# Key stacks from ScalarE's masked copies inside the first expert layer, and GpSimd without weight splits between the layers

## The chip, the cores and the metric

One Trainium2 chip; the program runs on one of its cores. The metric is the device time of one execution, in microseconds (us). Before the change it is 463.54 us, the median of 3 runs (463.34 to 464.06).

## The reference

Two tensors of 2 x 512 rows of 128 numbers pass through four residual steps. Cut to what matters:

```
x = x + memory_mix(ctx, layernorm(x))            # shifted rows and a small convolution
x = x + experts0(layernorm(x))                   # 8 experts, top 2, hidden size 256
x = x + attention(layernorm(x), ctx, ctx)        # 16 heads of 8, 77 keys
x = x + experts1(layernorm(x))                   # 160 experts, top 8, hidden size 64, and a shared one

# attention
q = x @ Wq.T + bq;  k = ctx @ Wk.T + bk;  v = ctx @ Wv.T + bv      # split in 16 heads
out = softmax(q k^T * 8**-0.5) v @ Wo.T + bo
```

The keys depend on ctx alone, so they can be made long before the attention begins.

## The kernel before

The program is written engine by engine, each engine's instructions in the order of the code, with semaphores between them. The order of the text is the order on the engine: nothing is scheduled later.

**Precision.** A weight or an activation in 32 bits is split in a rounded high part and the rest, and a product is three matmuls (function `three`, L1143 to L1145). GpSimd splits the weights of both expert layers (`split_part`: L477 makes the high part, L480 the low one).

**First expert layer.** Rounds 0 to 7 are the experts; each has 4 units (2 halves of the rows x 2 halves of the hidden size), so there are units 0 to 31. The code of rounds 0 and 1 (units 0 to 7) stands by itself ("the first body"), the rest is a loop of three passes over the same two rounds. Per unit TensorE makes two up products, and some units later a down product; ScalarE makes silu (L613) and the rounded hidden part (`high`, L643); VectorE makes the gate product (L868), the weighed product (L921) and the low part of the hidden values (L926). TensorE waits for the low part before the down product. GpSimd splits the weights of a round, the up part and the down part apart.

**Routing of that layer.** While units 0 to 2 run, VectorE ranks the experts for each row: two comparisons of all pairs (L874, L875), a product and a sum in 16 bits (L878, L880), a reduction, then `chosen` (L882). TensorE waits for `chosen` in `places` (L1198, L1200: one product and seven small ones), behind unit 1's up products. VectorE waits for the places (L902), forms three 16-bit parts of the weights (L906 to L909), and TensorE transposes them (L1208), behind unit 2's up products; a copy (L913) follows, and then the first `combine` (L1236), behind which all the other units stand.

**Key stacks.** `k3` holds the keys in 96 partitions per group of 4 heads. `stack_keys` on GpSimd, which runs behind the last split of the first expert layer, splits it (L515, L519), then writes for each batch 4 masked copies (L523: each head sees only its own 8 rows) and 32 rows of constants that pick the head's maximum (L527). TensorE waits for `k_stack` ahead of the first scores (L1307).

**Between the layers.** After the last down product, ScalarE and VectorE copy the two halves, TensorE turns them back (L1274), VectorE adds them, takes statistics and normalises (L795: four tiles of 128 x 128, each half); TensorE transposes (L1155), and the query products follow. VectorE's low part of the normalised rows is L809. GpSimd, behind `stack_keys`, splits rounds 0 and 1 of the second expert layer, makes the second queries' low parts (`queries1_low`, L540), clears `parts1`, and splits rounds 2 and 3. It then waits for the rows of the second expert layer.

Of the kernel before, what the change touches and what calls it, by code (L numbers as in the profile page):

```python
# [7 lines left out]
ALU = mybir.AluOpType  # L8
# [19 lines left out]

E1, INTER, TOP, ROUTED_SCALE = 160, 64, 8, 2.5

CELL = 32
# [27 lines left out]
def build_program(nc, x, ctx, conv_w, conv_b, split_in, consts_in, rows_in, bqk_in, w0_in, sel0_in, w1_in, sel1_in, out):  # L59
# [5 lines left out]
    with stack:  # L65
# [3 lines left out]
        def sem(name):  # L69
            return stack.enter_context(nc.semaphore(name))  # L70
# [152 lines left out]
        k3_ready = sem("k3_ready")  # L223
        k_stack_ready = sem("k_stack_ready")
        v_ready = sem("v_ready")
        q_psum = sem("q_psum")
# [223 lines left out]
        def _(pool):  # L450
# [31 lines left out]

            def split(s, up, down):
                def body(j):
                    for i in range(s.body):
# [6 lines left out]
                        split_part(w_hi[slot][:, up:down], w_lo[slot][:, up:down], raw[slot][:, up:down], down - up,  # L492
                                   s.down_split, r * 2)
                s.run(pool, body)

# [12 lines left out]

            def stack_keys():
                pool.wait_ge(eb_hi_ready, 2)  # L510
                pool.tensor_tensor(eb_lo[:, :], rows[0:1, EB:EB + E1], eb_hi[:, :].bitcast(F32), ALU.subtract)\
                    .then_inc(eb_lo_ready, 1)

# [4 lines left out]
                low = slice(2 * HG * D, STACK)  # L518
                step(pool.tensor_tensor(k3_part[low, :, :, :], k3[low, :, :, :], k3_part[low, :, :, :].bitcast(F32),  # L519
                                        ALU.subtract))  # L520
                for b in range(B):
                    for g in range(GROUPS):
                        step(pool.tensor_tensor(  # L523
                            k_stack[0:STACK, b, g * HG:(g + 1) * HG, :],
                            k3_part[:, g, b, :].bitcast(F32).unsqueeze(1).broadcast_to([STACK, HG, C]),
                            const[0:STACK, HMASK:HMASK + HG].unsqueeze(2).broadcast_to([STACK, HG, C]), ALU.mult))
                    pool.tensor_tensor(k_stack[STACK:P, b, :, :],  # L527
                                       const[STACK:P, HSEL:HSEL + H].unsqueeze(2).broadcast_to([P - STACK, H, C]),
                                       const[STACK:P, ONES:ONES + 1].unsqueeze(2).broadcast_to([P - STACK, H, C]), ALU.mult)\
                        .then_inc(k_stack_ready, 1)  # L530
                    pool.wait_ge(k_stack_ready, b + 1)

# [38 lines left out]

            split(s0, 2 * HID0, 3 * HID0)
            stack_keys()
            for r in range(2):
                split1(r)
            queries1_low()
            pool.wait_ge(q1_lo_ready, GROUPS)
            pool.memset(parts1[:, :, :, :], 0.0).then_inc(parts1_zeroed, 1)
# [9 lines left out]
        def _(act):  # L588
# [48 lines left out]
            act.activation(eb_hi[:, :], rows[0:1, EB:EB + E1], ACT.Copy).then_inc(eb_hi_ready, 1)  # L637

            def stream(s):
                def high(u, v):  # L640
# [4 lines left out]
                def body(j):  # L645
                    u = j * (s.body * s.per)
                    for v in range(s.body * s.per):
                        if not (known(j) and v == 0):
                            silu(s, u, v)
                        if not known(j) or v > s.ahead:  # L650
                            high(u, v - s.ahead - 1)
                s.run(act, body)
                for v in range(-s.ahead - 1, 0):
# [483 lines left out]
        def _(pe):  # L1137
# [178 lines left out]

            pe.wait_ge(k_stack_ready, B)
            pe.wait_ge(q_lo_ready, GROUPS)
# [248 lines left out]
```

## Time and profile before

| | us |
|---|---|
| median of 3 runs | 463.54 |
| the profiled execution | 463.06 |
| its span, first to last instruction | 461.3 |
| TensorE busy (matmuls) | 410.4 |
| VectorE busy | 382.0 |
| ScalarE busy | 261.0 |
| GpSimd busy | 190.5 |
| first expert layer in its steady part | about 43 to 104 |
| end of that layer to the first query product | 118.1 to 128.8 |
| attention | about 135 to 184 |
| second expert layer | from about 197 |

The profile is that of one execution. Times inside it are counted from the start of the span. An instruction's duration covers its own pipeline, so two instructions of one engine that follow each other can overlap by about 0.1 us in the rows.

### The profile page before, as it was taken

How to read it: one execution, taken by the hardware profiler on the slowest of the kernel's cores; microseconds unless marked ns; L12 is line 12 of the kernel's file. 1: busy time of each engine (PE TensorE's matmuls, PEld its weight loads, DVE VectorE, ACT ScalarE, POOL GpSimd, SP SyncE). 2: the span in 40 equal slices, each digit the busy share in tenths (PEclk: the TensorE clock that was granted, in tenths of full speed). 3: DMA queues.
4: the chain of work that ended last, by engine and by line, in shares of the span. 5: the costliest groups of instructions: out<-in, count | busy, mean ns of one | idle time of the engine just before them, and what ended most of it. 6: DMA issues, size and time to landing. Idle time of an engine off the chain costs nothing.

```text
span 461.3 us, 5801 instructions
## 1 busy us (share of the span) xinstructions
PE 410.4 (89%) x1830; PEld 289.9 (63%) x1830; DVE 382.0 (83%) x542; ACT 261.0 (57%) x403; POOL 190.5 (41%) x152
## 2 busy tenths in 40 slices
PE   0389999997477998998998999999999999999995
PEld 0387777774244434665776677777777777777773
DVE  0888988889796565866999999999999999987785
ACT  1146544443158374676664477666676666666662
POOL 3271154359937700283053444455555555500000
PEclk9959999999678599798998999999999999999999
DMA  3510121103020200001011111111111111000001
GB/s 103 199 34 1 35 66 40 35 1 97 4 88 0 69 23 2 1 0 47 3 50 49 48 50 48 50 48 50 48 46 32 27 44 51 5 4 3 2 0 46
DMA packets 11623, 17.86 MB, mean 39 GB/s; under 512 B 3892, under 2 KB 7884, under 8 KB 11596
## 3 DMA queue, kind: packets, MB, share of 16 engines
q1 hardware_dynamic: 11596, 17.53, 12.9%
q8 instruction: 13, 0.21, 0.2%
q14 instruction: 14, 0.11, 0.1%
HBM read 17.00 MB, written 0.52 MB: 38 GB/s over the span
## 4 chain that ended last, share of the span: by engine, by line
PE 74%; DVE 15%; issue 4%; ACT 4%; DMA 2%; SPq 0%; DVEq 0%; ACTq 0%
PE psum L1143 22%; PE psum L1144 19%; PE psum L1145 19%; DVE xn L795 3%; PE psum L1452 3%; PE psum L1334 2%; PE psum L1365 2%; DMA shifted<-x 2%; DVE stats L783 1%; DVE nmax L976 1%; PE psum L1307 1%; DVE h_lo L926 1%; DVE stacks L1110 1%; PE psum L1236 1%; PE psum L1343 1%
## 5 line engine op out<-in xcount | busy, mean ns | idle before, releaser
L1143 PE MATMUL psum<-xT_hi,w_hi 128*128 128x512 f32 x224 | 96.2, 429 | 1.7 <-ACT silu_out L744 1.6
L1144 PE MATMUL psum<-xT_lo,w_hi 128*128 128x512 f32 x224 | 90.3, 403 | 0.0
L1145 PE MATMUL psum<-xT_hi,w_lo 128*128 128x512 f32 x224 | 90.2, 403 | 0.0
L477 POOL TENSOR_TENSOR w_hi<-raw,const 128x512 fp32r<-128x512 f32 (+1 forms) x36 | 38.2, 1061 | 112.4 <-PE psum L1145 110.2
L1110 DVE TENSOR_TENSOR stacks<-hw,stacks 128x1024 fp32r<-128x1024 f32 x40 | 60.2, 1504 | 0.8
L1143 PEld LDWEIGHTS psum<-xT_hi,w_hi 128*128 128x128 f32 x224 | 42.9, 192 | 23.4 <-issue 9.1
L750 ACT ACTIVATE stacks<-hw 128x1024 fp32r<-128x1024 f32 x40 | 42.3, 1057 | 23.2 <-DVE hw L1104 23.2
L480 POOL TENSOR_TENSOR w_lo<-raw,w_hi 128x512 fp32r<-128x512 f32 (+1 forms) x36 | 53.8, 1494 | 2.8
L1145 PEld LDWEIGHTS psum<-xT_hi,w_lo 128*128 128x128 f32 x224 | 43.1, 193 | 10.4
L1144 PEld LDWEIGHTS psum<-xT_lo,w_hi 128*128 128x128 f32 x224 | 43.2, 193 | 7.7 <-issue 0.2
L1143 PE MATMUL psum<-stacks,h_hi 128*128 128x512 f32 x96 | 38.6, 402 | 0.6 <-DVE stacks L1110 0.6
L613 ACT ACTIVATE silu_out<-psum 128x512 f32<-128x512 f32 x32 | 19.2, 599 | 34.9 <-PE psum L1145 34.9
L1145 PE MATMUL psum<-stacks,h_lo 128*128 128x512 f32 x96 | 38.1, 397 | 0.0
L1110 DVE TENSOR_TENSOR stacks<-values_room,stacks 128x1024 fp32r<-128x1024 f32 x20 | 36.6, 1828 | 1.7 <-ACT stacks L750 1.7
L1144 PE MATMUL psum<-stacks,h_hi 128*128 128x512 f32 x96 | 37.8, 394 | 0.0
L477 POOL TENSOR_TENSOR h_hi<-raw,const 128x512 fp32r<-128x512 f32 x16 | 23.4, 1460 | 33.0 <-PE psum L1145 32.7
L744 ACT ACTIVATE silu_more<-psum 128x512 f32<-128x512 f32 x40 | 23.8, 594 | 15.6 <-PE psum L1145 15.5
L926 DVE TENSOR_TENSOR h_lo<-hw,h_hi 128x512 fp32r<-128x512 f32 x32 | 29.3, 918 | 0.0
L1110 DVE TENSOR_TENSOR par_lo<-values_room,par_hi 128x1024 fp32r<-128x1024 f32 x20 | 25.3, 1264 | 3.7 <-ACT par_hi L750 3.7
L480 POOL TENSOR_TENSOR h_lo<-raw,h_hi 128x512 fp32r<-128x512 f32 x16 | 22.4, 1400 | 1.3
L643 ACT ACTIVATE h_hi<-hw 128x512 fp32r<-128x512 f32 x32 | 20.0, 624 | 5.1 <-DVE hw L921 5.0
L691 ACT ACTIVATE gate<-psum 77x512 f32<-77x512 f32 x32 | 17.1, 591 | 8.5 <-PE psum L1365 8.3
(226 smaller groups left out, 866.3 us busy)
## 6 DMA issues: line engine op xcount, KB each, us to landing
raw<-w_in SPq DMA_DIRECT2D x20, 512.0 KB, 3.6
raw<-w_in SPq DMA_DIRECT2D x8, 384.0 KB, 3.1
par<-split_in SPq DMA_DIRECT2D x1, 801.0 KB, 6.9
sel<-sel_in SPq DMA_DIRECT2D x20, 32.0 KB, 3.4
resid<-x SPq DMA_DIRECT2D x1, 512.0 KB, 5.5
out<-resid SPq DMA_DIRECT2D x2, 256.0 KB, 2.5
shifted<-x SPq DMA_DIRECT2D x2, 128.0 KB
conv_w_sb<-conv_w SPq DMA_DIRECT2D x1, 256.0 KB, 4.7
```

Source lines behind the costliest of these rows:

```text
L477: pool.tensor_tensor(high, full, const[:, ONES:ONES + 1].broadcast_to([P, width]), ALU.mult)\
L480: pool.tensor_tensor(low, full, high.bitcast(F32), ALU.subtract).then_inc(done, 1)
L613: act.activation(silu_out[:, v % 2, :], bank[2 + v % 2], ACT.Silu).then_inc(s.silu, 1)
L643: act.activation(h_hi[v % NH][:, :], hw[:, v % 2, :], ACT.Copy).then_inc(s.hi, 1)
L691: act.activation(exps[:, i % NE, :], bank[head_bank(i)][0:C, :], ACT.Exp, scale=SCALE).then_inc(exp_done, 1)
L744: act.activation(silus[w % NSILU][:, i * HALF:(i + 1) * HALF], bank[i], ACT.Silu).then_inc(l1_silu, 1)
L750: act.activation(h1_hi[w % NH1], weighed[w % NHW], ACT.Copy).then_inc(l1_hi, 1)
L926: dve.tensor_tensor(h_lo[v % NH][:, :], hw[:, v % 2, :], h_hi[v % NH][:, :].bitcast(F32), ALU.subtract).then_inc(s.lo, 1)
L1110: dve.tensor_tensor(h1_lo[w % NH1], weighed[w % NHW], h1_hi[w % NH1].bitcast(F32), ALU.subtract)\
L1143: mm(dst, wh, rh, start=start, stop=False)
L1144: mm(dst, wh, rl, start=False, stop=False)
L1145: return mm(dst, wl, rh, start=False, stop=stop)
```

## The change

GpSimd no longer writes the masked copies of the keys. After the splits of rounds 0 and 1 of the first expert layer it runs `part_keys`: the split of `k3` and the constant rows of both batches. ScalarE writes the masked copies, one head at a time for both batches (`stack_head`), four heads behind each of units 4 to 7 of the first body. Behind the last split of that layer GpSimd makes one short row (`bias_low`), then the second queries' low parts, and only then the splits of rounds 0 and 1 of the second expert layer.

```
+FIRST_KEYS, KEYS_EACH = 4, 4
...
-            def split(s, up, down):
+            def split(s, up, down, after_first):
...
                         split_part(w_hi[slot][:, up:down], w_lo[slot][:, up:down], raw[slot][:, up:down], down - up,
                                    s.down_split, r * 2)
+                    if known(j):
+                        after_first()
                 s.run(pool, body)
...
-            def stack_keys():
-                pool.wait_ge(eb_hi_ready, 2)
-                pool.tensor_tensor(eb_lo[:, :], rows[0:1, EB:EB + E1], eb_hi[:, :].bitcast(F32), ALU.subtract)\
-                    .then_inc(eb_lo_ready, 1)
+            def part_keys():
...
-                step(pool.tensor_tensor(k3_part[low, :, :, :], k3[low, :, :, :], k3_part[low, :, :, :].bitcast(F32),
-                                        ALU.subtract))
+                pool.tensor_tensor(k3_part[low, :, :, :], k3[low, :, :, :], k3_part[low, :, :, :].bitcast(F32),
+                                   ALU.subtract).then_inc(k3_parted, 1)
+                pool.wait_ge(k3_parted, 1)
                 for b in range(B):
-                    for g in range(GROUPS):
-                        step(pool.tensor_tensor(
-                            k_stack[0:STACK, b, g * HG:(g + 1) * HG, :],
-                            k3_part[:, g, b, :].bitcast(F32).unsqueeze(1).broadcast_to([STACK, HG, C]),
-                            const[0:STACK, HMASK:HMASK + HG].unsqueeze(2).broadcast_to([STACK, HG, C]), ALU.mult))
                     pool.tensor_tensor(k_stack[STACK:P, b, :, :],
...
-                        .then_inc(k_stack_ready, 1)
-                    pool.wait_ge(k_stack_ready, b + 1)
+                        .then_inc(k_rows_ready, 1)
+                    pool.wait_ge(k_rows_ready, b + 1)
...
-            split(s0, 2 * HID0, 3 * HID0)
-            stack_keys()
+            split(s0, 2 * HID0, 3 * HID0, after_first=part_keys)
+            bias_low()
+            queries1_low()
+            pool.wait_ge(q1_lo_ready, GROUPS)
             for r in range(2):
                 split1(r)
-            queries1_low()
-            pool.wait_ge(q1_lo_ready, GROUPS)
             pool.memset(parts1[:, :, :, :], 0.0).then_inc(parts1_zeroed, 1)
...
+            def stack_head(h):
+                act.wait_ge(k3_parted, 1)
+                act.activation(k_stack[0:STACK, :, h, :], k3_part[:, h // HG, :, :].bitcast(F32), ACT.Copy,
+                               scale=const[0:STACK, HMASK + h % HG:HMASK + h % HG + 1]).then_inc(k_stack_ready, 1)
...
+                        if known(j) and v >= FIRST_KEYS:
+                            for h in range((v - FIRST_KEYS) * KEYS_EACH, (v - FIRST_KEYS + 1) * KEYS_EACH):
+                                stack_head(h)
...
-            pe.wait_ge(k_stack_ready, B)
+            pe.wait_ge(k_stack_ready, H)
+            pe.wait_ge(k_rows_ready, B)
```

On GpSimd, the place at the end of the first body: before, the splits of round 1 are followed by the loop. L311 and L328 are the loop's own instructions, and L477 behind them is the first split of round 2.

```order
L477 TENSOR_TENSOR w_hi<-raw,const 128x256 [waits l0_up_split]
L480 TENSOR_TENSOR w_lo<-raw,w_hi 128x256 [waits l0_down_split]
L311 UNCONDITIONAL_BRANCH [waits l0_down_split]
L311 ISA
L328 ISA [waits l0_loaded0]
L477 TENSOR_TENSOR w_hi<-raw,const 128x512 [waits l0_a_ready]
```

After the change the same place reads as follows (L481 and L484 are the two halves of a split, L518 and L522 the split of the keys, L526 the constant rows):

```order
L481 TENSOR_TENSOR w_hi<-raw,const 128x256 [waits l0_up_split]
L484 TENSOR_TENSOR w_lo<-raw,w_hi 128x256 [waits l0_down_split]
L518 TENSOR_TENSOR k_part<-k,const 96x616 [waits k3_ready,l0_down_split]
L522 TENSOR_TENSOR k_part<-k,k_part 32x616 [waits pool_step]
L526 TENSOR_TENSOR stacks<-const 32x1232 [waits k3_parted]
L526 TENSOR_TENSOR stacks<-const 32x1232 [waits k_rows_ready]
L315 UNCONDITIONAL_BRANCH [waits k_rows_ready]
```

Four instructions stand between the splits of round 1 and the loop, each behind a semaphore of the one ahead.

On GpSimd between the expert layers, before the change (L511 is the short row, L540 the second queries' low parts):

```order
L511 TENSOR_TENSOR eb_lo<-rows,eb_hi 1x160 [waits eb_hi_ready]
L515 TENSOR_TENSOR k_part<-k,const 96x616 [waits k3_ready]
L519 TENSOR_TENSOR k_part<-k,k_part 32x616 [waits pool_step]
L523 TENSOR_TENSOR stacks<-k_part,const 96x308 [waits pool_step] x4
L527 TENSOR_TENSOR stacks<-const 32x1232 [waits pool_step]
L523 TENSOR_TENSOR stacks<-k_part,const 96x308 [waits k_stack_ready]
L523 TENSOR_TENSOR stacks<-k_part,const 96x308 [waits pool_step] x3
...
L477 TENSOR_TENSOR w_hi<-raw,const 128x512 [waits l0_down,l1_loaded0,k_stack_ready]
L480 TENSOR_TENSOR w_lo<-raw,w_hi 128x512 [waits l1_up_split]
```

And after it:

```order
L534 TENSOR_TENSOR eb_lo<-rows,eb_hi 1x160 [waits eb_hi_ready]
L545 TENSOR_TENSOR stacks<-gated,stacks 32x512 [waits q1_full_ready,q1_hi_ready,eb_lo_ready]
L545 TENSOR_TENSOR stacks<-gated,stacks 32x512 [waits q1_full_ready,q1_hi_ready]
L545 TENSOR_TENSOR stacks<-hw,stacks 32x512 [waits q1_full_ready,q1_hi_ready] x2
L481 TENSOR_TENSOR w_hi<-raw,const 128x512 [waits l0_down,l1_loaded0,q1_lo_ready]
```

The stretch from the short row to the second queries' low parts holds nothing any more; the eight instructions of rounds 0 and 1 stand behind it, ahead of the memset and of the eight of rounds 2 and 3.

On ScalarE, units 4 and 5 of the first expert layer after the change (L618 is silu, L653 the rounded hidden part, L646 the masked copies; before, the L646 rows were not there and the others stood in the same order):

```order
L618 ACTIVATE silu_out<-psum 128x512 [waits l0_gated,l0_b_ready]
L653 ACTIVATE h_hi<-hw 128x512 [waits l0_hw]
L646 ACTIVATE stacks<-k_part,const 96x2x77 [waits k3_parted] x4
L618 ACTIVATE silu_out<-psum 128x512 [waits l0_gated,l0_b_ready]
L653 ACTIVATE h_hi<-hw 128x512 [waits l0_hw]
L646 ACTIVATE stacks<-k_part,const 96x2x77 [waits k3_parted] x4
```

Four copies stand behind each unit's pair; no table load is added.

## Rows read from the trace of the kernel before

**Rows 1.** Stretches: length, busy PE, PEld, DVE, ACT, POOL (x count), clock, DMA share, GB/s

```profile
36.00:37.00 1.00, 1.00 (x4) 0.75 (x4) 0.93 (x6) 0.11 (x1) 0.00 (x0) 0.57 0.00 0
43.00:104.00 61.00, 61.00 (x249) 44.01 (x248) 52.66 (x80) 30.34 (x54) 26.43 (x24) 1.00 0.11 33
115.00:116.00 1.00, 0.76 (x2) 0.67 (x3) 1.00 (x2) 0.00 (x0) 0.92 (x2) 0.68 0.00 0
```

**Rows 2.** Timeline of GpSimd: start, duration, instruction, [idle ahead of it <- what ended it]

```profile
31.36 1.06 POOL L480 TENSOR_TENSOR w_lo<-raw,w_hi 128x256 fp32r<-128x256 f32 x1
44.09 1.04 POOL L477 TENSOR_TENSOR w_hi<-raw,const 128x512 fp32r<-128x512 f32 x1 [11.68 <-PE psum L1145]
...
105.09 1.20 POOL L515 TENSOR_TENSOR k_part<-k,const 96x616 fp32r<-96x616 f32 x1
106.37 1.85 POOL L519 TENSOR_TENSOR k_part<-k,k_part 32x616 fp32r<-32x616 f32 x1
...
118.50 2.24 POOL L527 TENSOR_TENSOR stacks<-const 32x1232 fp32r<-32x1232 f32 x1
...
157.92 1.26 POOL L480 TENSOR_TENSOR h_lo<-raw,h_hi 128x512 fp32r<-128x512 f32 x1
```

**Rows 3.** Timeline of VectorE, the routing of the first expert layer

```profile
32.99 0.69 DVE L874 TENSOR_TENSOR turned<-lg 128x512 bf16<-128x512 f32 x1
...
34.78 0.42 DVE L880 TENSOR_TENSOR turned<-turned 128x512 bf16<-128x512 bf16 x1
...
35.96 0.20 DVE L882 TENSOR_SCALAR chosen<-rank 128x64 f32<-128x64 f32 x1
...
39.37 0.22 DVE L902 SCALAR_TENSOR_TENSOR comb<-psum,comb 128x64 f32<-128x64 f32 x1
```

**Rows 4.** Timeline of TensorE, units 0 to 2 of the first expert layer

```profile
29.27 3.42 PE L1189 MATMUL psum<-par,shifted 128*128 128x8 f32 x16
...
33.97 0.63 PE L1143 MATMUL psum<-xT_hi,w_hi 128*128 128x512 f32 x1
34.40 0.63 PE L1144 MATMUL psum<-xT_lo,w_hi 128*128 128x512 f32 x1
...
37.38 0.33 PE L1198 MATMUL psum<-chosen,const 128*128 128x64 f32 x2
...
40.66 0.62 PE L1208 MATMUL psum<-ident_bf,parts 128*24 128x128 bf16 x8
42.05 0.39 PE L1236 MATMUL psum<-combT,sel 24*128 24x512 bf16 x1 [0.77 <-DVE combT L913]
```

**Rows 5.** Waits from 104 to 120: who waited for whom, us in total, times, longest

```profile
PE psum L1143 <- DVE h_lo L926: 3.1, 3, 1.7
```

**Rows 6.** Timeline of VectorE: low parts and normalised tiles, with GpSimd idle or busy

```profile
102.39 0.69 DVE L926 TENSOR_TENSOR h_lo<-hw,h_hi 128x512 fp32r<-128x512 f32 x1
...
113.28 3.02 DVE L926 TENSOR_TENSOR h_lo<-hw,h_hi 128x512 fp32r<-128x512 f32 x2
...
122.30 4.56 DVE L795 TENSOR_SCALAR xn<-resid,mv,rstd 128x128 f32<-128x128 f32 x4
...
186.76 1.11 DVE L795 TENSOR_SCALAR xn<-resid,mv,rstd 128x128 f32<-128x128 f32 x4
```

**Rows 7.** TensorE: last up product, slow down products, first query product

```profile
107.97 0.39 PE L1145 MATMUL psum<-xT_hi,w_lo 128*128 128x512 f32 x1
...
115.24 0.72 PE L1143 MATMUL psum<-h_hi,w_hi 128*128 128x512 f32 x1 [1.68 <-DVE h_lo L926]
...
128.81 0.74 PE L1143 MATMUL psum<-xT_hi,par_hi 128*96 128x512 f32 x1 [1.41 <-DVE xT_lo L809]
```

**Rows 8.** Timeline of ScalarE: key rows, and the end of the expert layer

```profile
30.78 1.20 ACT L626 ACTIVATE k<-psum,bqk 96x154 f32<-96x154 f32 x4
...
118.13 0.60 ACT L657 ACTIVATE shifted<-psum 128x512 f32<-128x512 f32 x1 [4.11 <-PE psum L1145]
```

**Rows 9.** VectorE in the attention, the last maxima of the second batch

```profile
161.63 0.17 DVE L985 CAST nmax_pad<-nmax 128x16 fp32r<-128x16 f32 x1
```

More of the change, by code:

```diff
@@ L224, in build_program @@
         k_stack_ready = sem("k_stack_ready")
+        k3_parted = sem("k3_parted")
+        k_rows_ready = sem("k_rows_ready")
         v_ready = sem("v_ready")
@@ L529, in stack_keys, with bias_low @@
                                        const[STACK:P, ONES:ONES + 1].unsqueeze(2).broadcast_to([P - STACK, H, C]), ALU.mult)\
-                        .then_inc(k_stack_ready, 1)
-                    pool.wait_ge(k_stack_ready, b + 1)
+                        .then_inc(k_rows_ready, 1)
+                    pool.wait_ge(k_rows_ready, b + 1)
+            def bias_low():
+                pool.wait_ge(eb_hi_ready, 2)
+                pool.tensor_tensor(eb_lo[:, :], rows[0:1, EB:EB + E1], eb_hi[:, :].bitcast(F32), ALU.subtract)\
+                    .then_inc(eb_lo_ready, 1)
+                pool.wait_ge(eb_lo_ready, 1)
             def queries1_low():
```

## The prediction

> **What bounds the kernel now.** I read the busy time by stretches first. From 43 to 104 us, the steady part of the first expert layer, TensorE is busy for 61.00 of 61.00 us at full clock, while ScalarE works 30.34 and GpSimd 26.43 [rows 1]. So whatever delays the start of that part is not made good inside it, and what ScalarE gets added there is hidden if it fits. Then the timelines. GpSimd has finished the splits of round 1 at 32.42 (31.36 + 1.06) and idles 11.68 us until 44.09 [rows 2]: in that hole the new `part_keys` lies. The reader should look at what VectorE does in the same hole. From 32.99 on it forms the routing, and TensorE comes for it twice: for `chosen` ahead of L1198, and for the 16-bit parts ahead of L1208 at 40.66; the first combine at 42.05 then waits 0.77 us for the copy behind them [rows 3, 4]. Last, the end of the layer and what follows it, 104 to 129: TensorE waits three times, 3.1 us, for VectorE's low parts [rows 5], and its first query product waits for VectorE too [rows 7], and VectorE is slow while GpSimd works.
>
> **What GpSimd's work costs VectorE.** Four normalised tiles (L795) take 4.56 us at 122.30, with splits running on GpSimd, and 1.11 at 186.76, with GpSimd idle. Two low parts take 3.02 us at 113.28 in the time of the key copies, where one takes 0.69 at 102.39 [rows 6]. In 4.56 us there is one tile for each split instruction of about 1.1: a VectorE instruction waits until GpSimd's current one ends, runs, and the next one waits again. It costs GpSimd too: L519 at 106.37 took 1.85 us, its neighbour L515 of as many elements 1.20 [rows 2]; a subtraction should be somewhat dearer, so I take 1.4 for it once it runs. The Trainium skill ("SBUF — State Buffer", the section on engine ports and contention) states this as an exclusive lock on a port pair that both engines share: an instruction of VectorE with two SBUF inputs, or in a two-port mode, and one of GpSimd that reads SBUF fully block each other. The rows above agree with that for 32-bit operands. By that rule the 16-bit product and sum, L878 and L880, block as well, and term 1 is the +8.9 below; if they did not, it would be about +4.7.
>
> **Term 1, the start of the first expert layer.** `part_keys` is four instructions behind each other: 1.20 (L515), about 1.4 (L519), and twice 2.24 (L527) [rows 2], some 7.2 us from 32.5 on. Against it VectorE brings L874, L875, L878 and L880, each with two SBUF inputs. One after the other: L874 (ready at 32.99) waits until 33.7 and runs to 34.35; GpSimd's second to 35.75; L875 to 36.4; the third, 2.1 more, to 38.5; L878 to 38.9; the fourth to 41.0; L880 to 41.4, where it ended at 35.2 before (34.78 + 0.42). `chosen` moves from 36.16 (35.96 + 0.20) to 42.4, by 6.2 us [rows 3]. TensorE came to L1198 at 37.38 [rows 4], so it stands for 5.0 us.
>
> That idle time should cost it its clock. At 115 to 116, behind the 3.1 us of waits, the granted clock falls through 0.68 [rows 1, 5], and the down product there takes 0.72 where a product took 0.39 [rows 7]. At the low level (1.2 GHz) sixteen small products took 3.42 us (L1189) and big ones start every 0.43 (33.97, 34.40) [rows 4]; the places took under 2.0 at the high one (L1198 at 37.38, VectorE's L902 behind them at 39.37 [rows 3]). So: places from 42.45 to 45.8, while L902 is ready for them at 45.6; unit 2's six up products to 48.4 (6 x 0.43); the transposes (0.62 before, say 0.9) to 49.3; the copy 0.7; and the combine at 50.0 instead of 42.05 [rows 4]: 8.0 us late. The clock came back before at 36 to 37 (0.57 in that microsecond [rows 1]), 4.3 us behind the end of L1189 at 32.69, all of it big products [rows 4]. Here such a stretch begins in full only at the combine, so I add 0.9 for products that still run slowly (0 if the clock is back at once, 1.9 if four more microseconds run at half speed). **Term 1 is +8.9.** Ends: with the clock kept, the delay is VectorE's alone, +6.1; if the two comparisons alone block in full, and the small steps behind them once or twice, about +4.7; high end +9.9.
>
> **Term 2, the tail of the first expert layer.** The last up product ends at about 108.2 (107.97 and a start-to-start of 0.24) [rows 7]. Behind it VectorE has a gate product, three weighed products and low parts, with ScalarE's rounded copies between. Undisturbed, at 0.6 to 0.7 each [rows 6] and 0.6 per copy of ScalarE (as L657's 0.60 [rows 8]), the chain gate 31, weighed 29, low 28, weighed 30, low 29, weighed 31, copy, low 31 ends at 113.85, and its down product at about 114.8. Before, ScalarE took the finished half at 118.13 [rows 8]. **Term 2 is -3.3**; -2.6 if the clock falls there all the same.
>
> **Term 3, the normalised rows.** The four tiles at 122.30 fall from 4.56 to 1.11 [rows 6], since rounds 0 and 1 are no longer split beside them; statistics, low part and first query product (128.81 [rows 7]) follow one by one. **Term 3 is -3.4** (-3.2 to -3.5). The second half's tiles lie beside the query products and pay nothing.
>
> **Term 4, the attention.** GpSimd's splits move behind the second queries' low parts. Before, it was through at 159.2 (157.92 + 1.26) [rows 2]; now eight more instructions, four pairs of 1.04 and 1.26 [rows 2] with small gaps, 9.8 us, lie ahead, so it works until 169 of the old time. L985 at 161.63, which took 0.17 [rows 9] and on which the last transposition of maxima waits, can now wait for one instruction, 0 to 1.3, and so can a sum of 1024 elements behind it. **Term 4 is +0.7** (0 to 1.5). The splits are done long before the second expert layer at 197.
>
> **Terms of nothing.** ScalarE's sixteen copies are 96 x 154, like the four of L626 that took 1.20 [rows 8]: 1.2 us behind each of four units. Units come every 2.3 us there (54 instructions of ScalarE, two a unit, in 61 us), and ScalarE uses half of that [rows 1], so they fit, and delay the next silu by up to 1 us. Behind it stand the gate product and the low part; TensorE has no gap in that part, which I read as low parts that lie ready; without that cover it would be up to 1 us a unit, four in all. The Trainium skill ("ScalarE: Activation LUTs", its cost of one ACTIVATE) gives 186 ns, 93 for a pointer scale and 0.833 per element, less 93 of overlap; by that page four would take an estimated 1.3 us, and the sum stays. The keys gain nothing by coming early: GpSimd had them at 120.74 (118.50 + 2.24) [rows 2], and even the first query product comes at 128.81 [rows 7].
>
> **The sum.** 8.9 - 3.3 - 3.4 + 0.7 = +2.9. Against its own execution that is 463.06 + 2.9 = 466.0 (its span of 461.3 and 1.8 around it); the median of the runs shown lies 0.5 above that execution, so the forecast is 466.4 us, slower.
>
> **The rivals.**
> *The collision is milder than the gain.* TensorE keeps its clock over the 5 us, or VectorE gets through between the third and fourth instruction: term 1 of 4.7 to 6.1 and the rest as above give -1.3 to +0.1, so 462.2 to 463.6. For it: tiny instructions of VectorE pass in 0.17 [rows 9], though GpSimd was idle there. Against it: 5 us is more idle time than that which cost the clock at 115.
> *Faster: the routing is not held up.* If the comparisons, which read one small tensor of 64 numbers twice, and the 16-bit ones don't need what GpSimd holds, term 1 is at most 1, as `chosen` has 1.2 us to spare (36.16 against 37.38 [rows 3, 4]): 463.5 - 6.7 + 1.0 + 0.3 makes some 458. It decides as soon as term 1 is under 5.1. Against it: low parts with two SBUF inputs of 512 elements do wait [rows 6], and these are alike in form.
> *Much slower: ScalarE.* If its copies push silus, and with them low parts, beyond TensorE's need, up to 4 us come on top: 470.4. Against it: ScalarE is half idle there [rows 1].
>
> **How the numbers follow.** Forecast 0.60, ScalarE 0.05, milder collision 0.17, routing free 0.18. A measurement of this kernel can tell some 0.2% from no change, 0.93 us. Of the milder case 0.14 lies within that, 0.02 above it and 0.01 below: slower 0.67, same 0.14, faster 0.19. The forecast's own range is 464.0 to 468.5 (term 1, 2 or 4 at its end, one at a time). To leave out no more than 2 in 10 the range goes down through the milder case and up to all terms at their high ends but for a tenth or two: 461.8 to 469.2.
>
> **What would show it.** In the changed kernel's profile: L874 to L880 stretched so that `chosen` comes at about 42; TensorE idle for some 5 us ahead of the places, the granted clock near 0.5 behind that, and the first combine near 50; four tiles at 1.1 us behind the layer, and the query products some 6.7 us closer to the last up product; masked copies in fours of 1.2 us with TensorE still without a gap. What would prove me wrong is a routing chain at its old times, or a TensorE that waits in units 8 to 12.

## The result, and the profile after

| | before | after |
|---|---|---|
| median, us | 463.34 (461.38 to 464.93, 7 runs) | 467.19 (466.19 to 470.1, 7 runs) |
| span of the profiled execution, us | 461.3 | 464.0 |
| mean granted clock | 0.936 | 0.945 |

The changed kernel is slower by 0.77%: the ratio is 1.0077, with a 95% interval of 1.0049 to 1.0104. The prediction said slower, 466.4 us in a range of 461.8 to 469.2.

The line numbers move by 11 to 13: L874 and L875 are now L887 and L888, L878 and L880 are L891 and L893, L882 is L895, L926 is L939, L795 is L808, L985 is L998, L1143 to L1145 are L1156 to L1158. In this execution the first comparison of the routing starts 1.03 us earlier than before (31.96 against 32.99 [rows 3]). Nothing of the change lies ahead of it; over the profiles of this study it started between 31.96 and 35.08. So everything at the start is read from that comparison on.

**The start.** GpSimd and VectorE in the hole in which `part_keys` now lies, of the kernel after:

```profile
32.06 1.66 POOL L518 TENSOR_TENSOR k_part<-k,const 96x616 fp32r<-96x616 f32 x1
33.80 1.83 POOL L522 TENSOR_TENSOR k_part<-k,k_part 32x616 fp32r<-32x616 f32 x1
35.71 4.69 POOL L526 TENSOR_TENSOR stacks<-const 32x1232 fp32r<-32x1232 f32 x2
```

```profile
31.96 0.69 DVE L887 TENSOR_TENSOR turned<-lg 128x512 bf16<-128x512 f32 x1
32.57 1.70 DVE L888 TENSOR_TENSOR turned<-lg 128x512 bf16<-128x512 f32 x1
34.30 1.61 DVE L891 TENSOR_TENSOR turned<-turned,tri_bf 128x512 bf16<-128x512 bf16 x1
35.95 2.35 DVE L893 TENSOR_TENSOR turned<-turned 128x512 bf16<-128x512 bf16 x1
38.33 0.69 DVE L894 TENSOR_REDUCE rank<-turned 128x64 f32<-128x512 bf16 x1
39.05 1.40 DVE L895 TENSOR_SCALAR chosen<-rank 128x64 f32<-128x64 f32 x1
```

Four instructions of VectorE are stretched, and each ends shortly after one of GpSimd's ends, GpSimd's third at about 38.1 and its fourth at 40.40. The reduction between them (L894) ran at its own 0.69, and the tiny `chosen` (L895), which took 0.20 [rows 3], took 1.40. `chosen` ends 8.49 us behind the first comparison instead of 3.17. The three other kernels with the keys in the routing (`filled`, `memset_first` and `splits_back`, below) stretch it another way: GpSimd starts on the keys there before the first comparison, which takes 0.88 to 0.89, the next three take 1.98 to 2.35, and `chosen` runs at 0.19 to 0.20. It ends 8.50 us behind the first comparison there too.

TensorE behind it, of the kernel after:

```profile
40.51 0.43 PE L1211 MATMUL psum<-chosen,const 128*128 128x64 f32 x2 [3.51 <-DVE chosen L895]
40.78 3.04 PE L1213 MATMUL psum<-chosen,const 128*128 128x56 f32 x14
...
46.51 1.03 PE L1221 MATMUL psum<-ident_bf,parts 128*24 128x128 bf16 x8
48.31 0.38 PE L1249 MATMUL psum<-combT,sel 24*128 24x512 bf16 x1 [0.77 <-DVE combT L926]
```

It stands 3.51 us, then the places, unit 2's products and the transposes run at the low clock. The granted clock was low through unit 1's products, read 1.00 while TensorE stood (38 to 40), and fell in the microsecond from 40 (0.91, then 0.50 from 41); it is back within the microsecond from 47 (0.67), so the combine (0.38) is fast again. The combine comes 16.35 us behind the first comparison instead of 9.06: 7.3 us late.

Stretches of the kernel after, with the columns of rows 1:

```profile
38.00:39.00 1.00, 0.00 (x0) 0.00 (x0) 0.97 (x2) 0.00 (x0) 0.92 (x2) 1.00 0.00 0
...
41.00:42.00 1.00, 1.00 (x7) 1.00 (x6) 0.62 (x5) 0.47 (x3) 0.00 (x0) 0.50 0.00 0
...
47.00:48.00 1.00, 0.54 (x6) 0.27 (x3) 0.42 (x1) 0.00 (x0) 0.00 (x0) 0.67 0.00 0
49.00:104.00 55.00, 55.00 (x224) 39.58 (x223) 49.23 (x72) 31.87 (x64) 24.04 (x22) 1.00 0.12 37
```

TensorE again has no gap in the steady part. From the combine to the end of the last up product it takes 66.14 us, before 66.15, although ScalarE does its copies there:

```profile
55.08 1.35 ACT L646 ACTIVATE stacks<-k_part,const 96x154 fp32r<-96x154 f32 x4
```

**The tail and what follows.** Waits of TensorE from 104 to 123, then VectorE, then TensorE's first query product, of the kernel after:

```profile
PE psum L1156 <- DVE h_lo L939: 1.1, 3, 0.5
PE psum L1287 <- ACT shifted L670: 0.7, 1, 0.7
```

```profile
118.77 1.47 DVE L939 TENSOR_TENSOR h_lo<-hw,h_hi 128x512 fp32r<-128x512 f32 x2
...
125.48 1.11 DVE L808 TENSOR_SCALAR xn<-resid,mv,rstd 128x128 f32<-128x128 f32 x4
```

```profile
128.53 0.74 PE L1156 MATMUL psum<-xT_hi,par_hi 128*96 128x512 f32 x1 [1.41 <-DVE xT_lo L822]
```

The three waits for low parts are 1.1 us instead of 3.1 [rows 5], two low parts take 1.47 instead of 3.02, and four normalised tiles 1.11 instead of 4.56 [rows 6]. From the end of the last up product, read as the start of the one behind it (114.45, before 107.97 + 0.23 [rows 7]), to ScalarE's half at 121.31 it is 6.9 us instead of 9.9; from there to the first query product 7.2 instead of 10.7 [rows 7, 8].

**The attention.** VectorE and GpSimd at the maxima of the second batch, of the kernel after:

```profile
156.56 2.74 DVE L998 CAST nmax_pad<-nmax 128x16 fp32r<-128x16 f32 x1
159.34 0.97 DVE L999 TENSOR_TENSOR nmax_pad<-nmax,nmax_pad 128x16 fp32r<-128x16 f32 x1
...
162.31 0.45 DVE L998 CAST nmax_pad<-nmax 128x16 fp32r<-128x16 f32 x1
```

```profile
155.76 3.52 POOL L583 MEMSET parts<- 128x4096 bf16 x1
159.23 1.05 POOL L481 TENSOR_TENSOR w_hi<-raw,const 128x512 fp32r<-128x512 f32 x1
```

A cast of 16 columns waited until GpSimd's memset had ended (155.76 + 3.52 = 159.28, the cast's end at 159.30). Before, the memset lay at 145.73 and the splits of rounds 2 and 3 behind it, and GpSimd was through at 159.2 [rows 2]. Now the splits of rounds 0 and 1 come first, everything behind them is 10 us later, and GpSimd works until 169. TensorE in the same stretches:

```profile
150.00:155.00 5.00, 4.79 (x16) 1.81 (x15) 3.64 (x9) 2.15 (x5) 4.69 (x5) 0.50 0.37 105
155.00:160.00 5.00, 5.00 (x18) 2.43 (x19) 4.60 (x5) 2.04 (x4) 4.94 (x3) 0.50 0.33 105
160.00:165.00 5.00, 4.59 (x15) 2.04 (x17) 4.49 (x12) 2.28 (x5) 4.69 (x5) 0.50 0.01 3
165.00:170.00 5.00, 5.00 (x24) 1.82 (x16) 3.06 (x5) 2.69 (x6) 3.81 (x4) 0.50 0.39 105
```

The same stretches of the kernel before:

```profile
150.00:155.00 5.00, 5.00 (x18) 1.92 (x16) 3.35 (x10) 1.95 (x5) 4.69 (x5) 0.50 0.00 0
155.00:160.00 5.00, 5.00 (x18) 2.43 (x19) 2.31 (x7) 2.25 (x4) 3.95 (x4) 0.50 0.36 108
160.00:165.00 5.00, 4.95 (x25) 2.51 (x24) 3.63 (x10) 2.81 (x6) 0.00 (x0) 0.69 0.36 105
```

The clock fell at 146 and was low until 170, some 24 us; before it fell at 146 as well and was back at 163, after some 17 us, and from 147 to 163 TensorE had no gap over 0.1 us. Now it has three of 0.2 us there, two of them for VectorE's maxima. From the first query product to the first projection of the second batch ("the projection" below) it takes 58.0 us, before 54.2. From the first query product to the end it is 335.5 us, before 332.5.

**Where the time went**, in the profiled pair: start of the routing -1.0 (not of the change), start of the first expert layer +7.3, steady part 0, tail -3.1, normalised rows -3.45, everything from the first query product on +3.0. The sum is +2.75, and the spans differ by 2.7. The medians differ by 3.85; of the 1.1 between that and the sum, 1.0 is the early start of this execution.

### The profile page after: what moved, and what is told of

Read it like the earlier page. It is cut to its first block, busy times and chain, and to the rows that moved or that the text cites. A ratio compares the mean times of both kernels' runs of the same rounds, so it can differ in the third digit from the quotient of the medians.

```text
span 464.0 us, 5810 instructions
## 1 busy us (share of the span) xinstructions
PE 410.7 (89%) x1830; PEld 287.7 (62%) x1830; DVE 383.8 (83%) x542; ACT 265.4 (57%) x419; POOL 184.0 (40%) x144
## 4 chain that ended last, share of the span: by engine, by line
PE 73%; DVE 16%; ACT 4%; issue 4%; DMA 2%; SPq 0%; DVEq 0%; ACTq 0%
PE psum L1156 22%; PE psum L1158 19%; PE psum L1157 19%; PE psum L1466 3%; DVE xn L808 2%; PE psum L1348 2%; PE psum L1379 2%; DMA shifted<-x 2%; DVE nmax L989 2%; DVE stats L796 1%; DVE nmax_pad L998 1%; PE psum L1249 1%; PE psum L1320 1%; ACT stacks L763 1%; DVE hw L1117 1%
## 5 line engine op out<-in xcount | busy, mean ns | idle before, releaser
L1156 PE MATMUL psum<-xT_hi,w_hi 128*128 128x512 f32 x224 | 96.1, 429 | 2.6 <-ACT silu_out L757 1.2
L1158 PE MATMUL psum<-xT_hi,w_lo 128*128 128x512 f32 x224 | 89.8, 401 | 0.0
L481 POOL TENSOR_TENSOR w_hi<-raw,const 128x512 fp32r<-128x512 f32 (+1 forms) x36 | 37.4, 1038 | 110.1 <-PE psum L1158 108.0
L1123 DVE TENSOR_TENSOR stacks<-hw,stacks 128x1024 fp32r<-128x1024 f32 x40 | 58.8, 1471 | 0.8
L1156 PEld LDWEIGHTS psum<-xT_hi,w_hi 128*128 128x128 f32 x224 | 42.8, 191 | 24.6 <-issue 9.0
L484 POOL TENSOR_TENSOR w_lo<-raw,w_hi 128x512 fp32r<-128x512 f32 (+1 forms) x36 | 53.8, 1493 | 2.8
L1158 PEld LDWEIGHTS psum<-xT_hi,w_lo 128*128 128x128 f32 x224 | 43.0, 192 | 10.3
L1156 PE MATMUL psum<-stacks,h_hi 128*128 128x512 f32 x96 | 38.4, 400 | 0.0
L1158 PE MATMUL psum<-stacks,h_lo 128*128 128x512 f32 x96 | 37.9, 394 | 0.0
L618 ACT ACTIVATE silu_out<-psum 128x512 f32<-128x512 f32 x32 | 19.1, 597 | 32.6 <-PE psum L1158 32.6
L481 POOL TENSOR_TENSOR h_hi<-raw,const 128x512 fp32r<-128x512 f32 x16 | 23.5, 1470 | 32.7 <-PE psum L1158 32.4
L939 DVE TENSOR_TENSOR h_lo<-hw,h_hi 128x512 fp32r<-128x512 f32 x32 | 27.0, 843 | 0.1
L484 POOL TENSOR_TENSOR h_lo<-raw,h_hi 128x512 fp32r<-128x512 f32 x16 | 23.4, 1460 | 1.3
L653 ACT ACTIVATE h_hi<-hw 128x512 fp32r<-128x512 f32 x32 | 20.0, 625 | 3.4 <-DVE hw L934 3.2
```

The source lines that it names most:

```text
L481: pool.tensor_tensor(high, full, const[:, ONES:ONES + 1].broadcast_to([P, width]), ALU.mult)\
L484: pool.tensor_tensor(low, full, high.bitcast(F32), ALU.subtract).then_inc(done, 1)
L618: act.activation(silu_out[:, v % 2, :], bank[2 + v % 2], ACT.Silu).then_inc(s.silu, 1)
L653: act.activation(h_hi[v % NH][:, :], hw[:, v % 2, :], ACT.Copy).then_inc(s.hi, 1)
L939: dve.tensor_tensor(h_lo[v % NH][:, :], hw[:, v % 2, :], h_hi[v % NH][:, :].bitcast(F32), ALU.subtract).then_inc(s.lo, 1)
L1123: dve.tensor_tensor(h1_lo[w % NH1], weighed[w % NHW], h1_hi[w % NH1].bitcast(F32), ALU.subtract)\
```

## Theories

**A**: the start's loss comes from GpSimd's `part_keys` beside the routing, and the attention's loss from the splits of rounds 0 and 1, which push GpSimd's work out over the last maxima. **B**, for the start: the keys' early place costs nothing by itself, TensorE's lost clock is the loss, so that products in the hole would save it. **C**, for the attention: the splits are innocent, and either the memset or the clock by itself is the loss.

The texts on what was expected call the rival of each run B, whichever it is. In that of `filled` the names are the other way round: there A counts on a gain from the held clock, which is B here.

The names of the runs stand in the headings. All ratios are to the kernel before, measured on the same chip beside them.

### wait_parts: the keys behind the routing

```
 def part_keys():
+    pool.wait_ge(parts0_ready, 1)
     ...
     pool.wait_ge(k3_ready, GROUPS)
```

> The changed kernel, with one wait more: GpSimd's split of the keys starts only when VectorE has handed over the 16-bit parts of the routing (L922 in the changed kernel), so the four instructions lie behind the routing chain. Theory A (the routing is held up by GpSimd's four instructions, some 7 us with the clock): chosen comes 4 us behind the first comparison as before the change, TensorE has no stall and keeps its clock, and the time falls by 6 to 7.5 us, to about 460. Rival B (the loss at the start comes from elsewhere, ScalarE's copies or the clock of the first microseconds): no more than 1 us is gained, 466 to 467. Low parts of units 0 and 1 may wait instead, up to 1 us.

Measured: 460.51 us, ratio 0.9922 (0.9901 to 0.9942). GpSimd waits for VectorE's last routing part:

```profile
41.58 1.21 POOL L519 TENSOR_TENSOR k_part<-k,const 96x616 fp32r<-96x616 f32 x1 [8.47 <-DVE parts L923]
```

```profile
33.69 0.68 DVE L889 TENSOR_TENSOR turned<-lg 128x512 bf16<-128x512 f32 x1
34.41 0.42 DVE L892 TENSOR_TENSOR turned<-turned,tri_bf 128x512 bf16<-128x512 bf16 x1
34.87 0.42 DVE L894 TENSOR_TENSOR turned<-turned 128x512 bf16<-128x512 bf16 x1
...
36.05 0.19 DVE L896 TENSOR_SCALAR chosen<-rank 128x64 f32<-128x64 f32 x1
```

All four are at their own length again, and `chosen` ends 3.16 us behind the first comparison. The combine is 9.93 us behind it (9.06 before, 16.35 after). The low parts of units 0 to 2 now wait beside the keys (0.93, 1.53 and 1.70 us at L940), and TensorE doesn't notice: from the combine to the first query product it takes 80.16, in the changed kernel 80.22. One wait turns the change from 0.8% slower into 0.8% faster. Theory A holds for the start.

### filled: products in the hole

```
+for _ in range(14):
+    mm(bank[7], w_hi[0][:, 0:P], xT_hi[:, 0:HALF], start=True, stop=True)
 pe.wait_ge(chosen_ready, 1)
```

> The changed kernel, with 14 products of 512 columns into a bank that nothing reads, ahead of TensorE's wait for chosen: they fill the stall without changing what VectorE and GpSimd do. Theory A (the stall costs twice, as a wait of some 3.5 to 5 us and as a clock that falls): the places take 1.9 us instead of 3.3 and unit 2's products 1.4 instead of 2.6, so 1 to 2.5 us faster, 465 to 466. Rival B (the clock has no part in it, the routing chain alone sets the combine): the same time within 0.5 us, 467.

Measured: 468.92 us, ratio 1.0105 (1.0076 to 1.0134). TensorE's last rows ahead of the combine and some behind:

```profile
39.76 3.38 PE L1208 MATMUL psum<-xT_hi,w_hi 128*128 128x512 f32 x14
43.64 0.43 PE L1213 MATMUL psum<-chosen,const 128*128 128x64 f32 x2 [0.50 <-DVE chosen L895]
43.92 1.68 PE L1215 MATMUL psum<-chosen,const 128*128 128x56 f32 x14
...
50.32 0.60 PE L1251 MATMUL psum<-combT,sel 24*128 24x512 bf16 x1 [0.77 <-DVE combT L926]
```

The fourteen places take 1.68 instead of 3.04, and the combine is 15.24 us behind the first comparison instead of 16.35. But TensorE waits 0.54 for a gate product until 46.94, the clock falls in the microsecond in which that wait begins (0.70), and stays at 0.50 until 56. From the combine to the query product it costs 82.82 instead of 80.22. What the filling saved came back as a loss later, and of the 1 to 2.5 us that were expected from the held clock none shows in the time. So B isn't borne out; what a clock that stays high would bring here isn't shown, as it didn't stay. `splits_back` is the better pair for the start, as its clock too was high until TensorE stood: its combine comes 16.21 behind the first comparison, and the stretch to the last up product is 2.7 us shorter than here.

This run also bears on C. Its attention is that of the changed kernel, the same work on GpSimd included, and yet it takes 54.5 us to the projection, where that took 58.0 and the kernel before 54.2. VectorE's maxima are late there as well, and TensorE waits for them for up to 1.21 us:

```profile
158.69 1.01 PE L1322 MATMUL psum<-stacks 96*128 96x308 f32 x2 [1.21 <-DVE nmax L989]
```

But the clock was high until 159 and low for some 7 us only. So what GpSimd's work costs in the attention depends on the clock that TensorE has there.

### memset_first and wait_memset: the memset out of the attention

```
+pool.memset(parts1[:, :, :, :], 0.0).then_inc(parts1_zeroed, 1)
 ...
 for r in range(2):
     split1(r)
-pool.memset(parts1[:, :, :, :], 0.0).then_inc(parts1_zeroed, 1)
```

The added line stands at GpSimd's start, ahead of all splits.

> The changed kernel, with the clearing of parts1 (3.5 us on GpSimd) at the start of the program, where GpSimd idles 15 us, instead of between the splits of rounds 1 and 2 of the second expert layer. Theory A (VectorE's cast of maxima waited 2.7 us for it, and the attention lost its clock's return by that): 1 to 3.5 us faster, 464 to 466. Rival B (the attention is late only because splits run beside it, or because the clock's return falls as it may): within 1 us of the changed kernel.

Measured: 469.65 us, ratio 1.0105 (1.0069 to 1.0141), above both expectations, though as a ratio not told apart from the changed kernel's 1.0077. In its profile the first comparison comes at 34.28, and the clock stays low until 54, so that the steady part takes 1.5 us more. From the first query product to the end it is 335.3, in the changed kernel 335.5. VectorE at the cast that took 2.74 us, and at the last maxima:

```profile
160.20 0.28 DVE L998 CAST nmax_pad<-nmax 128x16 fp32r<-128x16 f32 x1
...
165.37 0.17 DVE L998 CAST nmax_pad<-nmax 128x16 fp32r<-128x16 f32 x1
165.58 1.19 DVE L999 TENSOR_TENSOR nmax_pad<-nmax,nmax_pad 128x16 fp32r<-128x16 f32 x1
```

The cast takes 0.28 again. But at the last maxima a split now holds the subtraction (1.19), and TensorE waits 1.07 us for it. The memset isn't the cause of the loss.

`wait_memset` has both edits.

> The changed kernel with both edits, the split of the keys behind the routing and the clearing of parts1 at the start. If both theories hold, the gains add: about 457 to 459, the old time less the 6.5 us that the quiet end of the layer gives. If the loss in the attention is the splits' own, 460.

Measured: 460.78 us, ratio 0.9924 (0.9903 to 0.9946): as `wait_parts`, and not the 457 to 459 of added gains; 460 was expected if the loss is the splits' own. It serves as the base of the next kernels.

### splits_back: only the early keys

```
 bias_low()
+for r in range(2):
+    split1(r)
 queries1_low()
 pool.wait_ge(q1_lo_ready, GROUPS)
-for r in range(2):
-    split1(r)
```

> The changed kernel, but GpSimd splits rounds 0 and 1 of the second expert layer's weights between the layers again, ahead of the second queries' low parts, as the kernel before did; the early key stacks stay. Theory A (the normalised rows gained 3.4 us because no splits run beside them, and the attention lost 3.0 us because they run there): four normalised tiles take some 4.5 us again instead of 1.11, from the end of the last copy of the expert layer (121.31) to the first query product 10.6 us instead of 7.2, and from that product to the end 332.5 instead of 335.5: sum +0.4, no change against the changed kernel (about 1.0085 against before). Rival B (the attention's loss has nothing to do with the splits but with the clock, which stayed low in it for 24.4 us instead of 16.6 by chance): +3.4 in front, nothing back: about 1.015 against before, with the low stretch still over 22 us.

Measured: 468.93 us, ratio 1.0084 (1.0053 to 1.0116). The tiles are slow again:

```profile
128.21 4.47 DVE L808 TENSOR_SCALAR xn<-resid,mv,rstd 128x128 f32<-128x128 f32 x4
```

From ScalarE's half to the query product it takes 10.6 us, as A said. From its first query product to the projection the attention takes 54.4 us (before 54.2, after 58.0). Behind that 2.5 us are lost again: the clock falls there at 189 and is low until 200, where it was low from 191 to 194 in the changed kernel. The time agrees with A and not with its rival (1.015), but of the 3 us from the query product to the end only 1 came back in this profile.

### before_splits: only the moved splits

The same edit the other way round, on the kernel before.

> The kernel before, with only the splits of rounds 0 and 1 moved behind the second queries' low parts; the key stacks are copied by GpSimd at their old place. Theory A: four normalised tiles at some 1.1 us, 3.4 us gained behind the expert layer, 3.0 lost in the attention: 0.9990 against before, with the attention's VectorE slower. Rival B (the attention's loss is no effect of the splits): 3.4 us gained and none lost, 0.9926. The start of the first expert layer and its tail are as in the kernel before in both.

Measured: 463.4 us, ratio 0.9976 (0.9953 to 0.9999). A's 0.9990 lies in the interval, B's 0.9926 doesn't.

```profile
122.15 1.12 DVE L795 TENSOR_SCALAR xn<-resid,mv,rstd 128x128 f32<-128x128 f32 x4
```

From the first comparison to the query product it takes 91.6 us instead of 95.8 (3.4 of it from ScalarE's half on), and the attention up to the projection 57.2 instead of 54.2: the attention pays for the splits without any of the new keys. So A's two sizes are both there, and the trade of one place for the other is worth about 1 us net.

### late_splits: the splits behind the maxima

```
+pool.wait_ge(nmax_ready, NT)
 for r in range(2):
     split1(r)
```

> The kernel wait_memset, whose GpSimd also waits for the last maxima of the first attention before it splits rounds 0 and 1, so that no split lies beside the maxima. Theory A: from the first query product to the end some 332.7 us instead of 335.7, the time 3 us under that of wait_memset, 0.986 against before. Rival B: VectorE's waits beside the maxima (some 2 to 3 us in sum) disappear but the clock's low stretch decides, and the time stays at 0.992 against before. A third outcome is that the splits now run beside the work behind the maxima (exponentials' rows, values) and slow VectorE there: 0.992 to 0.996, with stretched instructions of VectorE behind 165.

Measured: 456.97 us, ratio 0.9823 (0.9791 to 0.9856). GpSimd, then VectorE's last maxima, then two stretches:

```profile
157.69 1.04 POOL L482 TENSOR_TENSOR w_hi<-raw,const 128x512 fp32r<-128x512 f32 x1 [16.46 <-DVE nmax_pad L1001]
```

```profile
156.84 0.17 DVE L1000 CAST nmax_pad<-nmax 128x16 fp32r<-128x16 f32 x1
157.04 0.17 DVE L1001 TENSOR_TENSOR nmax_pad<-nmax,nmax_pad 128x16 fp32r<-128x16 f32 x1
```

```profile
150.00:155.00 5.00, 5.00 (x18) 2.33 (x18) 2.50 (x8) 2.12 (x4) 0.00 (x0) 0.50 0.00 0
...
159.00:160.00 1.00, 1.00 (x10) 0.25 (x3) 0.70 (x2) 0.39 (x2) 1.00 (x1) 0.98 0.00 0
```

The last maxima run at 0.17, TensorE has no gap over 0.1 us at the low clock, and the clock is back after some 17 us instead of 24. The attention up to the projection takes 54.5 us, and all from the first query product to the end 331.9, where A had 332.7; the ratio is a little better than A's 0.986, and B's 0.992 is excluded. The edit also moves the splits of rounds 2 and 3, which lay beside maxima in the kernel before. The third outcome didn't come: all of them end at 178.3, 10 us ahead of the second layer's first up product, and VectorE pays nothing for them that the path shows.

### attn_filled, late_filled and before_filled: products at the batch boundary

```
+for _ in range(5):
+    mm(bank[1], par_hi[:, 0:P], xT_hi[:, 0:HALF], start=True, stop=True)
 turn_max(NT // B - 1)
+for _ in range(3):
+    mm(bank[1], par_hi[:, 0:P], xT_hi[:, 0:HALF], start=True, stop=True)
```

> The kernel wait_memset, with eight added TensorE products of 512 columns into a free bank in the first attention: five ahead of the last transposition of maxima and three behind it, where TensorE waits for VectorE. They add nothing to the output. Theory A (splits beside the attention cost VectorE time, and the clock follows): no gain, 0.992 against before or a little over it. Rival B (the low clock of some 23 us in the attention is the loss, and idle time of TensorE around the last maxima keeps it low): the clock rises some 8 us earlier, from the first query product to the first up product of the second layer 66 us instead of 68.3, and 0.987 against before.

Measured: 458.74 us, ratio 0.9868 (0.9845 to 0.9892), as B had it (0.987): with the splits still beside the maxima, holding the clock alone wins back part of the loss. Its stretch around the boundary and one in which it was low before:

```profile
138.00:141.00 3.00, 2.91 (x13) 1.76 (x12) 1.61 (x4) 2.27 (x4) 2.19 (x2) 1.00 0.00 0
150.00:155.00 5.00, 3.76 (x23) 1.72 (x21) 4.11 (x10) 2.86 (x5) 4.67 (x4) 1.00 0.39 108
```

The clock stays at 1.00 from 129 to 175, and TensorE is now the one that waits (3.76 of 5.00 busy): for VectorE's maxima beside the splits, 1.18 and 1.47 us. To the projection it takes 51.4 us. There the clock falls (176 to 186), and from the projection to the second layer's first up product it takes 12.05 instead of 10.34 us. Together that is 63.4 us, where B had 66; the time gained less than this stretch (4.9 us in the profiles, 2.6 by the ratios).

> Late_splits and attn_filled together: GpSimd splits after the last maxima of the first attention, and eight added TensorE products into a free bank (they add nothing to the output) lie around the last transposition of maxima of the first batch. If the clock fell in late_splits because TensorE stood 2.2 us at 138 to 142, the fillers hold it, as in attn_filled, and VectorE's two waits of 1.5 and 1.2 us beside the splits in attn_filled go too: from the first query product to the last maxima some 29 us (33.2 and 30.9 in the two), and the time 0.976 to 0.980 against before. If attn_filled's high clock had another cause, the fillers cost their 1.8 us and the time is that of late_splits or above it: 0.982 to 0.986.

Measured: 455.58 us, ratio 0.9805 (0.9774 to 0.9837), between the two expectations and within the interval of `late_splits`. From the query product to the last maxima 29.65 us as expected, to the projection 50.2; the clock then falls at 174 and is low until 185. So the two gains add up in the attention, and part of them is given back behind it. It has the lowest median of this study, but it isn't told apart from `late_splits`.

> The kernel before with the same eight added products and nothing else changed. If the standing of TensorE at the batch boundary of the attention (1.2, 0.8 and 0.3 us of waits) is what takes the clock down at 146, the low stretch of 16.6 us disappears: from the first query product to the first up product of the second layer some 61 to 62 us instead of 64.6, 0.994 against before. If the fall has another cause: 1.00, or up to 1.8 us slower, 1.004.

Measured: 463.72 us, ratio 0.999 (0.9967 to 1.0014): no change, where 0.994 was expected if standing at the boundary is what takes the clock down. The clock does hold over the boundary, but falls at 154, where TensorE waited 0.94 us for maxima that stood behind GpSimd's splits, until 161; to the projection it takes 52.7 us, and from there 11.9 instead of 10.4. In the kernel before, filling alone buys nothing.

## Why the prediction came out as it did

**Term 1**, +8.9, measured +7.3 (+5.3 for `chosen`, where 6.2 stood). The mechanism is shown by `wait_parts`. Its parts: VectorE's first comparison got ahead of GpSimd's first instruction, and ran free (0.69), where the working let it wait until 33.7. On the other side `chosen`, taken as free at 0.20, waited 1.2 for GpSimd's last, and the pair at L526 took 4.69, where the working let two of 2.1 run. The delay of 5.3 is the same in the four profiles with this collision, whichever of VectorE's instructions waited. TensorE stood 3.5 us and not 5.0. From the places to the combine it took 7.8 us, where 7.55 stood. The 0.9 for a clock that is low behind the combine wasn't due: it was back at 47. In `memset_first` it was low until 54, and 1.5 us were lost so. Of the rival of a milder collision (4.7 to 6.1) neither form came: the clock did fall, and of the four that were named as blocked only the first passed. The rival of a free routing is refuted by the rows and by `wait_parts`, which shows its time, some 458 in the prediction and 460.5 measured.

**Term 2**, -3.3, measured -3.1, and **term 3**, -3.4, measured -3.45, are shown as sizes by the rows, and term 3 also by `splits_back`, where it comes back with 4.47 us for four tiles, and by `before_splits`.

**Term 4** is the one that was wrong: +0.7 in a range of 0 to 1.5, measured +3.0, and +3.8 up to the projection. The prediction counted one short wait ahead of the last transposition. It left out three things. The first is the memset, which is queued between rounds 1 and 2 and moved with them, to stand beside the maxima; a cast of 16 columns waited 2.74 us for it. The second is that the other maxima wait too. The third is the largest: the clock is back 7 us later, and 7 us at half speed are 3.5 us of work, an estimate. The prediction gave this term no clock at all. At the low clock TensorE was without a gap before, and now has three of 0.2 us. The pattern holds in the five profiles with GpSimd beside the last maxima and the clock's fall at the boundary (after, `wait_parts`, `memset_first`, `wait_memset`, `before_splits`): some 24 us low, with gaps of 0.2 to 1.1 us inside. In the three without gaps (before, `splits_back`, `late_splits`) it is some 17. That the gaps are the reason, and not VectorE's delays as such, is a pattern over profiles and wasn't tried by itself. `filled` is outside it: in its attention the clock was high at the boundary with the same waits of 1.17, 0.77 and 0.32 us, and low for some 7 us only, and the same GpSimd work cost 0.3 us to the projection there. Why the clock stayed high there is open. So the +3.0 is shown as the size in this profile and as the splits' doing by `before_splits` and `late_splits`, but it isn't a fixed price of the splits.

**The terms of nothing** stood: four copies take 1.35 us (1.2 was taken from L626, whose source is in PSUM and not in SBUF), and the steady part is the same to 0.01 us. By the Trainium skill ("ScalarE: Activation LUTs", section "What ACT_TABLE_LOAD costs", its figures for one ACTIVATE) the prediction had estimated 1.3 for four. The trace agrees with it at 1.35.

So in the profiled pair the +2.9 of the sum meets +2.75 by a term 1 that was 1.6 too large, a term 4 that was 2.3 too small, and an execution that started 1 us early. That 466.4 is near 467.2 is in part a cancelling, and so in part luck. One sum in the prediction doesn't come out: with one term at its end at a time, the forecast's own range is 463.6 to 467.4 and not 464.0 to 468.5.

## What to carry to other kernels

An engine that is idle isn't a free place when its work holds up the engine on which the bound one waits: look at what that other engine does in the same microseconds, and put the work behind it. GpSimd's keys cost 7 us beside the routing and 3 in the tail of the layer, the splits of two rounds 3.5 beside the normalised rows and 0.3 to 3.8 beside the maxima, by the clock there. Both cost nothing, or under 1 us, that the path shows in the steady part and behind the maxima; two waits that put it there, with the memset moved, turned +0.8% into -1.8%. When work is moved, list everything queued between it and its new place, and read at the new place whether short waits fall where TensorE is at its low clock.

## What the runs showed of the hardware

GpSimd's memset reads nothing and only writes, and VectorE's 32-bit cast of 16 columns took 2.73 to 2.74 us in the three profiles in which it met the memset of 3.52 (after, `wait_parts`, `before_splits`), and ended with it; with the memset moved the same cast took 0.28 (`memset_first`, `wait_memset`). The Trainium skill ("SBUF — State Buffer", section "Who interferes with whom") tells apart the two-port modes of VectorE, which collide with any instruction of GpSimd, and an instruction with two SBUF inputs, which collides with one that reads. The trace agrees with the first by the cast of 2.74 beside a memset that only writes. `chosen`, a comparison with one tensor input, took 1.40 instead of 0.20 and ended with a GpSimd instruction that reads; that is one profile.

Products put in to hold the clock held it over the stretch that they filled, and of the four kernels with them only `attn_filled` gained by more than the intervals over its base. In all four the clock fell later: in `filled` as a wait of 0.54 us began at 46.4, in `before_filled` behind one of 0.94 at 154, in `attn_filled` (176) and `late_filled` (174) about the end of waits of 0.81, 0.68 and 0.69 ahead of the projection.
